# One-hots of a degree count in blocks of 4 edge columns instead of 16

**Trace summary.** The page is one execution under the profiler, slowest core; times in us unless marked ns, Lnnn a source line. Parts: engine busy times, 40 slices in busy tenths (PEclk is TensorE's granted clock), DMA queues, the critical chain, the costliest instruction groups (busy, mean ns, idle before and its releaser), DMA issues. The chain is left out here.

```text
span 736.1 us, 16008 instructions
## 1 busy us (share of the span) xinstructions
PE 621.8 (84%) x4415; PEld 587.0 (80%) x4416; DVE 550.7 (75%) x1190; ACT 358.8 (49%) x791; POOL 429.6 (58%) x437
## 2 busy tenths in 40 slices
PE   4999999976999984688887999899889889899980
PEld 4999999973778763678787988799889889888870
DVE  6786655532687777398887888998899899899960
ACT  0132000001665564456665677667767676666740
POOL 3256500000057777888886677677677767676763
PEclk9999999999999985689999999999999999999995
DMA  8721000008237744545544344344434444343432
GB/s 287 172 77 54 1 0 0 0 0 243 79 120 234 231 152 137 196 124 123 131 81 75 60 84 83 61 80 66 83 60 84 73 71 79 64 81 63 86 37 35
DMA packets 58791, 69.27 MB, mean 94 GB/s; under 512 B 13074, under 2 KB 45019, under 8 KB 58636
## 3 DMA queue, kind: packets, MB, share of 16 engines
q0 software_dynamic: 21344, 27.65, 21.4%
q1 hardware_dynamic: 37420, 41.31, 19.2%
HBM read 32.05 MB, written 36.87 MB: 94 GB/s over the span
## 5 line engine op out<-in xcount | busy, mean ns | idle before, releaser
L508 POOL DMA_INDIRECT out_dram<-arena,y_row x112 | 186.0, 1661 | 35.7 <-issue 34.6
L488 POOL DMA_INDIRECT routed<-arena,dest x98 | 98.5, 1005 | 149.9 <-DVE dest L796 121.6
L1116 PE MATMUL bank<-xth,w1cur 128*128 128x256 f32 x448 | 135.7, 303 | 59.0 <-DVE xtl L908 46.3
L616 ACT ACTIVATE hbuf<-bank,b1cur 128x256 f32<-128x256 f32 x224 | 99.5, 471 | 137.5 <-PE bank L1118 137.5
L1007 PE MATMUL bank<-arena 125*98 125x64 bf16 x800 | 147.1, 363 | 4.6 <-DVE arena L696 4.6
L1007 PEld LDWEIGHTS bank<-arena 125*98 125x98 bf16 x800 | 146.8, 281 | 4.7 <-DVE arena L696 4.7
L1116 PEld LDWEIGHTS bank<-xth,w1cur 128*128 128x128 f32 x448 | 89.4, 199 | 69.8 <-issue 68.0
L1132 PE MATMUL bank<-w2h,hth 128*128 x448 | 130.7, 292 | 2.0 <-DVE htl L919 2.0
L1117 PE MATMUL bank<-xtl,w1cur 128*128 128x256 f32 x448 | 130.5, 291 | 0.0
L1118 PE MATMUL bank<-xth,w1cur 128*128 128x256 f32 x448 | 130.3, 291 | 0.0
L1133 PE MATMUL bank<-w2l,hth 128*128 x448 | 126.3, 282 | 0.0
(11 more groups left out here) (174 smaller groups left out, 1002.8 us busy)
## 6 DMA issues: line engine op xcount, KB each, us to landing
xg<-routed SPq DMA_DIRECT2D x56, 259.0 KB, 3.1
arena<-in_x_dram SPq DMA_DIRECT2D x6, 896.0 KB, 7.4
w1r<-in_L_ffn_W_dram SPq DMA_DIRECT2D x2, 2048.0 KB, 12.9
hbuf<-in_L_ffn_W_dram SPq DMA_DIRECT2D x8, 512.0 KB, 6.4
out_dram<-arena SPq DMA_DIRECT2D x7, 512.0 KB, 3.2
routed<-pad_rows SPq DMA_DIRECT2D x9, 259.0 KB, 4.0
out_dram<-arena SPq DMA_DIRECT2D x6, 384.0 KB, 2.6
out_dram<-arena,y_row POOLq DMA_INDIRECT x112, 4.0
```

Of the source, the lines that this page charges most:

```text
L488: pool.indirect_dma_start(out=routed[:, :], out_offset=bass.IndirectOffsetOnAxis(dest[0:rows, g % RINGS, k, j:j + 1], 0), in_=ring[g % RIN ...
L508: pool.indirect_dma_start(out=out[:, :], out_offset=bass.IndirectOffsetOnAxis(y_row[:, q, h:h + 1], 0), in_=ybuf[:, q % 2, h, :], in_offse ...
L616: act.activation(hbuf[:, b, m, :], bank[2 + 2 * b + m // 2][:, (m % 2) * TILE:(m % 2 + 1) * TILE], ACT.Gelu, bias=b1cur[:, b, m:m + 1]).th ...
L1116: pe.matmul(o, w1cur[:, b, 0, cols], xth[:, b, k, :], start=(k == 0), stop=False)
```

**Timings so far.**

| | before |
|---|---|
| time, median of 3 runs | 738.77 us (738.15 to 742.01) |
| span of the profiled execution | 736.1 us |
| PE busy | 621.8 us (84%) |
| DVE busy | 550.7 us (75%) |
| ACT busy | 358.8 us (49%) |
| POOL busy | 429.6 us (58%) |
| matmuls of the count (L1007) | 800, 147.1 us |
| one-hots of the count (L694, L696) | 50 and 50, 55.0 and 42.0 us |
| DVE idle before L694, ended by the matmuls of L1007 | 49.4 us |

**Computes.**

```python
deg = jnp.zeros((num_nodes,), jnp.float32).at[edge_index[1]].add(1.0)   # 100000 edges, 6250 nodes
degree_cent = deg / (num_nodes - 1)
# four features per node come from degree_cent and the node's noise
h = jax.nn.relu(feats @ W1 + b1)
x = x + (h @ W2 + b2)
# then: layer norm, router, the best 2 of 8 experts per node, each with two layers; added to x
```

**Patch.** The one-hots of a chunk are stored as four blocks of four columns. Within a block the column index is still innermost, so an operand's elements are now 4 elements (8 bytes) apart instead of 16 (32 bytes). VectorE still has one instruction for the high and one for the low part of a chunk, with the same number of elements; their patterns now have three free dimensions (block, number, column), with contiguous runs of 4 elements in the two inputs where there were 16, and the table of numbers is read once for each block. The two tables of numbers shrink to 4 columns. The number of matmuls, their shapes and the number of buffers stay.

```diff
--- before.py
+++ after.py
@@ -18,6 +18,7 @@
 
 LO = 64
 OH_TILES = 16
+QUAD = 4
 
 
 GROUP = 7
@@ -211,11 +212,11 @@
             assert used[0] <= at_feat + 12 * LO
             return view(used[0] - words, words)
 
-        oh_hi = hist(4 * HI * OH_TILES // 2).bitcast(BF16).rearrange("p (b j t) -> p b j t", b=4, t=OH_TILES)
+        oh_hi = hist(4 * HI * OH_TILES // 2).bitcast(BF16).rearrange("p (b q j t) -> p b q j t", b=4, j=HI, t=QUAD)
         at_dst = used[0]
-        oh_lo = hist(4 * LO * OH_TILES // 2).bitcast(BF16).rearrange("p (b j t) -> p b j t", b=4, t=OH_TILES)
-        num_hi = hist(HI * OH_TILES // 2).bitcast(BF16).rearrange("p (j t) -> p j t", t=OH_TILES)
-        num_lo = hist(LO * OH_TILES // 2).bitcast(BF16).rearrange("p (j t) -> p j t", t=OH_TILES)
+        oh_lo = hist(4 * LO * OH_TILES // 2).bitcast(BF16).rearrange("p (b q j t) -> p b q j t", b=4, j=LO, t=QUAD)
+        num_hi = hist(HI * QUAD // 2).bitcast(BF16).rearrange("p (j t) -> p j t", t=QUAD)
+        num_lo = hist(LO * QUAD // 2).bitcast(BF16).rearrange("p (j t) -> p j t", t=QUAD)
         dst_hi = hist(ECOLS // 2).bitcast(BF16)
         dst_lo = hist(ECOLS // 2).bitcast(BF16)
 
@@ -414,7 +415,7 @@
 
 
             for q, (t, n) in enumerate([(num_hi, HI), (num_lo, LO)]):
-                pool.iota(t, pattern=[[1, n], [0, OH_TILES]], base=0, channel_multiplier=0,
+                pool.iota(t, pattern=[[1, n], [0, QUAD]], base=0, channel_multiplier=0,
                           allow_small_or_imprecise_dtypes=True).then_inc(S["numbers"], 1)
             then(pool.memset(vec_w, 0.0))
             then(pool.memset(mix_bias, 0.0))
@@ -691,10 +692,13 @@
             def onehots(c, b):
 
                 cols = bass.ds(c * OH_TILES, OH_TILES)
-                dve.tensor_tensor(oh_hi[0:EP, b, :, :], dst_hi[0:EP, cols].unsqueeze(1).to_broadcast([EP, HI, OH_TILES]),
-                                  num_hi[0:EP, :, :], ALU.is_equal)
-                dve.tensor_tensor(oh_lo[0:EP, b, :, :], dst_lo[0:EP, cols].unsqueeze(1).to_broadcast([EP, LO, OH_TILES]),
-                                  num_lo[0:EP, :, :], ALU.is_equal).then_inc(S["onehot"], 1)
+                quads = OH_TILES // QUAD
+                dve.tensor_tensor(oh_hi[0:EP, b, :, :, :],
+                                  dst_hi[0:EP, cols].rearrange("p (q t) -> p q t", t=QUAD).unsqueeze(2).to_broadcast([EP, quads, HI, QUAD]),
+                                  num_hi[0:EP, :, :].unsqueeze(1).to_broadcast([EP, quads, HI, QUAD]), ALU.is_equal)
+                dve.tensor_tensor(oh_lo[0:EP, b, :, :, :],
+                                  dst_lo[0:EP, cols].rearrange("p (q t) -> p q t", t=QUAD).unsqueeze(2).to_broadcast([EP, quads, LO, QUAD]),
+                                  num_lo[0:EP, :, :].unsqueeze(1).to_broadcast([EP, quads, LO, QUAD]), ALU.is_equal).then_inc(S["onehot"], 1)
 
             for b in range(4):
                 onehots(b, b)
@@ -1004,7 +1008,8 @@
             def count(c, b):
                 pe.wait_ge(S["onehot"], c + 1)
                 for t in range(OH_TILES):
-                    mm = pe.matmul(bank[0][0:HI, 0:LO], oh_hi[0:EP, b, :, t], oh_lo[0:EP, b, :, t], start=False, stop=False)
+                    mm = pe.matmul(bank[0][0:HI, 0:LO], oh_hi[0:EP, b, t // QUAD, :, t % QUAD],
+                                   oh_lo[0:EP, b, t // QUAD, :, t % QUAD], start=False, stop=False)
                 mm.then_inc(S["onehot_used"], 1)
 
             with pe.Fori(0, 4) as i:
```

**Effect.** Faster: a run takes 7.3% less time than it did.

| | before | changed |
|---|---|---|
| time, median | 740.03 us | 686.47 us |
| ratio | | 0.9273, 95% interval 0.9251 to 0.9295 |
| span of the traced execution | 736.1 us | 708.5 us |
| matmuls of the count, 800 | 147.1 us | 74.4 us |
| one-hots of the count, mean ns | 1100 and 839 | 962 and 678 |

The traced execution of the changed kernel took 710.53 us and the four others took 684.79 to 687.20 us; the ratio rests on those four, and all that is read from this kernel's trace belongs to the 710 us.

A forecast was written before the change was run, and what follows sets the result against it. The count was taken as bound by TensorE's operand reads; afterwards VectorE sets the pace: from 9 us, 74 plus 20 us ends at 103, last matmuls at 105, 56 us earlier. 738.8 - 56 = 683 us, range 673 to 706.

The forecast's parts named there:

- 738.8 less 56: Whole kernel: the last chunk of matmuls ends at 105 instead of 160.57 us, 56 us earlier, giving 683 us.
- TensorE's reads, with a step of 32 bytes, set the pace: Count: the 32-byte operand step makes each matmul with weight load take 184 ns; a step of 8 bytes lifts that.
- 8 bytes are as good as adjacent elements, 90 ns a pair: Count, TensorE: an 8-byte step reads like adjacent elements, 0.55 ns a column; estimated 90 ns per pair, 1.44 us per chunk.
- VectorE then sets the pace, with 1.48 us a chunk: Count: VectorE, unhindered, makes a chunk in 1.48 us, so 50 chunks take 74 us.
- the feared doubling of its time by runs of 4 elements: Count, VectorE: loses its two-elements-a-cycle pace, twice 1.48 us a chunk; count ends at 178, kernel 756 us; slower overall 0.05.
- GpSimd would cost VectorE 20 us in the count: Count: VectorE's instructions lengthen beside GpSimd's subtractions, about 14 us now; 20 us allowed since idle time no longer absorbs any.
- the kernel loses what the count loses: Count to next stage: it starts when the count ends, GpSimd's preparation being done at 86.8 us; whole saving 56 us.

The follow-up runs named there:

- a second set: The changed kernel run once more without edit for a second trace: four other executions 683.95 to 688.40 us, the traced one 711.77 us.
- the written-out loop: Changed kernel with VectorE's chunk loop written out and four waits for GpSimd, ahead of chunks 10, 19, 22 and 25: 686.25 us, ratio 0.9301.

**Why the prediction was right.**

The forecast was 683 us, from 738.8 less 56; measured were 686.47 us, 53.6 less than 740.03. The cause that it named is the cause. But one number of the sum rests on a wrong reading, and the way from the end of the count to the kernel's time that it forecast is in none of the changed kernel's traces; that the sum came so near is in part luck.

- **That TensorE's reads, with a step of 32 bytes, set the pace of the count, and a step of 8 bytes lifts that: right, and the main cause of the whole gain.** A weight load and matmul took 184 ns before and 93 ns after (74.4 us for 800). With the new one-hots written but read at the old step the kernel took 738.3 us and the pair 184 ns, so nothing else in the change moves the pace. With a step of 16 bytes it was 181 ns and the kernel took 735.94 us, so almost the whole gain lies between 16 and 8 bytes. The Trainium skill ("SBUF — State Buffer", "Door 1") has lines of 16 bytes, full rate for successive accesses within one, and a penalty for each access that goes to a new one. These three numbers agree with that: at 16 and 32 bytes every element is in a new line, at 8 bytes every second one. The same note puts the stride that is free at 8 bf16 elements; read as a step of 8 elements, which is 16 bytes, the 181 ns decide against it.
- **That 8 bytes are as good as adjacent elements, 90 ns a pair: a number near the measured 93 ns, from a wrong reading.** The forecast took the 0.28 us of two matmuls with adjacent elements of 30 rows, 512 columns with their weight loads, as 0.55 ns a column. But a single one of these lasts 0.21 to 0.31 us (shortest, median, longest in ns, all 98 of the kernel before):

```profile
L1037 PE MATMUL bank<-arena x98: 214/225/309, 172.5 to 263.6; 30*128 30x128 bf16 x98
```

So the second began about 0.07 us after the first (0.28 - 0.21), and the 0.28 us are mostly the time that one matmul takes to run through, not a pace. The 184 ns that it was set against are a pace (147.1 us / 800; a single matmul of the count lasted 363 ns). Taken as a pace, the same row gives about 0.27 ns a column (0.07 us / 256), some 45 ns for the 162 columns of the count's pair, half of what was measured. The shapes differ, and no run read the count's operands with adjacent elements: whether 8 bytes are as good as that stays open.

- **That VectorE then sets the pace, with 1.48 us a chunk: right in size.** It wrote a chunk in 1.49 us; its compares took 0.97 and 0.69 us before and after, so the feared doubling of its time by runs of 4 elements (756 us) did not come. But TensorE needs the same, 16 x 93 ns = 1.49 us, also for a chunk that it had waited for: the two are level, so neither made faster alone should gain anything (that was not run).
- **That GpSimd would cost VectorE 20 us in the count: seen in a variant only.** Where VectorE was made to pause for the eight subtractions, the count ended at 108.3 us, and at 87.3 us where the subtractions were replaced by writes without reads; the difference is 21 us. In the trace of the changed kernel itself VectorE lost nothing, and the count ended at 87.2 us: with VectorE never idle, it can be GpSimd that waits, which the forecast did not foresee. In two traced executions of the changed kernel one subtraction of 2.8 us lasted over 62 us. The Trainium skill ("SBUF — State Buffer", "Who interferes with whom") says that a VectorE instruction with two SBUF inputs contends with a GpSimd instruction that reads SBUF and not with one that only writes. The traces agree: a memset of 128 x 1024 took 0.95 us in the midst of the compares, a small select that reads was held for 26 us.
- **That the kernel loses what the count loses: the step that failed where GpSimd was held up.** It holds only while GpSimd's preparation ends before the count. In the traced execution the count ended 73.3 us earlier and the kernel 27.6 us: the preparation, done at 86.8 us before, was done at 132.4 and ended last. Told by the start of the graph stage, the traces agree: it came 28.9 and 28.0 us earlier in the two traces of the changed kernel, 23.5 with GpSimd made to wait for the count, 51.9 with VectorE made to pause, 61.5 without the subtractions; the spans were 27.6, 26.4, 24.8, 52.3 and 61.0 us shorter. Behind that start nothing was gained or lost beyond some 1.6 us.
- **Why the time is 686 and not 710.** Where GpSimd was made to wait until the count's end, every execution took 713 to 716 us; where VectorE paused for it, every one took 684.6 to 688.4, the same as the changed kernel's untraced ones (684.8 to 687.2, and 684.0 to 688.4 in a second set). So in those the subtractions cannot have stood until the end of the count. That is inferred from the times; no trace of such an execution exists. Whether VectorE lost 20 us to them there, as forecast, or the preparation ended last behind an earlier count, is not shown; the sum of the forecast was met, its path to 686 us was not seen. Why the traced ones differ, twice out of twice, stays open. The lower granted clock in them is not it: the hold-up had begun before the clock fell, and at full clock the count's matmuls took the same 74.4 us and the held-up kernel was no faster.

**What to carry to other kernels.**

Look at the byte step of both matmul operands in SBUF: with bf16 operands 16 or 32 bytes apart the pairs of weight load and matmul came at half the pace that they had at 8 bytes, and blocks of four columns cost the writing engine nothing (compares of 0.97 and 0.69 us before and after). When a bottleneck is lifted, ask who used its pauses: an engine that had been waiting a third of the time leaves no gaps once it is busy without a break, and another engine's reads may then stand still. Where both must get on, give the second a fixed place by an explicit wait; here that cost nothing measurable on the median (686.25 against 686.15 us), and the traced execution, 710.53 and 711.77 us without the wait, took 685.85.

**What the runs showed of the hardware.**

- The cost of the read step jumps between 8 and 16 bytes: 93 ns for 98 + 64 columns at 8 bytes, 181 at 16, 184 at 32. Below 8 bytes nothing was measured.
- The hold-up of GpSimd is not a slowing by some factor: one instruction of 2.8 us lasted 62.8 us and ended at 85.6 us, 2.3 us after VectorE's last compare. Yet it isn't certain either: with the pauses of the written-out loop, small reading instructions came through beside the same compares in 0.5 to 2.2 us for each group, while without the subtractions one was held for 26 us. What decides between the two, the runs do not show.
- TensorE's pace in the count was the same at the two levels of the granted clock: 219 matmuls recorded from 40 to 60 us at 1.2 GHz in the changed kernel and 219 at 2.4 GHz with GpSimd held back, 74.4 us busy in both. What made the clock fall at 40 us in the one and not in the other, under the same stream of matmuls, the runs do not show.
